# A graph network layer pair: three arrays of partial sums in place of four behind the accumulating scatters

## What was changed

The accumulating scatters of the 164 groups are numbered one after the other (c) and go to array c % 3; each waits for the scatter c - 3. Three arrays are cleared, in 150 transfers in place of 200. The table stage reads three arrays and adds three to the node features. The path for other inputs (`adding`, which the run does not take) keeps four.

```diff
+ACCS = 3
...
-                    if s.c < TG * g.NCLEAR:
-                        clear(s.c // TG, s.c % TG)
+                    if s.c < ACCS * g.NCLEAR:
+                        clear(s.c // ACCS, s.c % ACCS)
...
+            def settled_adding():
+                pool.wait_ge(so.s_cleared, 16 * ACCS * g.NCLEAR)
+                for group in range(NA, NG):
+                    k = group % NTO
+                    pool.wait_ge(s_idx, group + 1)
+                    for j in range(g.columns(group)):
+                        c = group * TG + j
+                        if c - ACCS >= NA * TG:
+                            pool.wait_ge(s_sc[(c - ACCS) % TG], ((c - ACCS) // TG + 1) * 16)
+                        pool.indirect_dma_start(g.acc_dram[c % ACCS][:, :], bass.IndirectOffsetOnAxis(ap=idx[k][:, j:j + 1], axis=0),
+                                                total[k][:, j, 0:F], None, compute_op=ALU.add).then_inc(s_sc[j], 16)
...
-                adding(NA)
+                settled_adding()
...
-                for j in range(3):
+                for j in range(ACCS - 1):
                     sp.dma_start(loaded[q % 4][:, j, :, :], pair_rows(g.acc_dram[j], q)).then_inc(s_sums[q % 4], 16)
...
-                pool.dma_start(loaded[q % 4][:, 3, :, :], pair_rows(g.acc_dram[3], q)).then_inc(s_sums2[q % 4], 16)
+                pool.dma_start(loaded[q % 4][:, ACCS - 1, :, :], pair_rows(g.acc_dram[ACCS - 1], q)).then_inc(s_sums2[q % 4], 16)
...
-                    pe.wait_ge(s_sums[q % 4], q // 4 * 48 + 48)
+                    pe.wait_ge(s_sums[q % 4], (q // 4 + 1) * 16 * (ACCS - 1))
...
-                for j in range(TG):
-                    ins = nc.tensor.matmul(bank, g.ident[:, :], loaded[q % 4][:, j, b % 2, :], start=False, stop=j == TG - 1)
+                for j in range(ACCS):
+                    ins = nc.tensor.matmul(bank, g.ident[:, :], loaded[q % 4][:, j, b % 2, :], start=False, stop=j == ACCS - 1)
```

## The computation

```python
edge_index = jnp.stack([src, dst])
h = jnp.maximum(_layernorm(x), 0.0)
# layer 0: the receiver is edge_index[0] = src, so receivers come in no order
e = shifted_softplus(edge_attr @ W1 + b1) @ W2 + b2
x = x + segment_sum(h[dst] * e, src, num_segments=N)
h = jnp.maximum(_layernorm(x), 0.0)
# layer 1: two relational convolutions over the same edges, per edge type
x = x + rgcn(relu(rgcn(h, ...)), ...)
```

## Baseline

| what | value |
|---|---|
| time, median of 3 runs | 7093.62 us |
| the profiled execution: time, span | 7082.16 us, 7080.5 us |
| GpSimd (POOL) busy | 5364.0 us, 76% |
| TensorE (PE) busy | 5120.9 us, 72% |
| VectorE (DVE) busy | 4703.0 us, 66% |
| plain scatters, L1605 | 1008, 967 ns each |
| accumulating scatters, L1620 | 653, 1594 ns each, begun from 1405.4 to 2643.8 us |
| reads of the arrays in the table stage, L1703 and L1718 | 147 and 49, begun from 2651.2 to 2769.0 us |
| mean DMA share from 1500 to 1900 us | 0.92 |

### Its profile

How to read it: one execution, slowest core, us unless ns; L and a number is a source line. 1 busy time by engine, 2 the same in 40 slices (tenths; PEclk the granted TensorE clock), 3 DMA queues, 4 the chain that set the end, 5 groups by cost and what they waited for, 6 DMA issues and landing times. The chain is left out here.

```text
span 7080.5 us, 129168 instructions
## 1 busy us (share of the span) xinstructions
PE 5120.9 (72%) x35587; PEld 4518.2 (64%) x35587; DVE 4703.0 (66%) x12212; ACT 2400.8 (34%) x4088; POOL 5364.0 (76%) x5119
## 2 busy tenths in 40 slices
PE   4887888788888867666766666666776666677666
PEld 4666666677776757666666556665666666666665
DVE  7777777666766755666666666666666666666666
ACT  4666666644444434222222222222111112111112
POOL 5777777788888885777777777776777777777776
PEclk9999999999999988778788887878778878777878
DMA  5777676598999976222222222222222222222222
GB/s 159 182 184 183 183 185 162 150 188 185 190 186 188 188 136 198 58 58 58 58 59 58 58 58 58 58 59 53 57 58 59 59 58 59 59 58 58 58 58 52
DMA packets 813555, 749.47 MB, mean 106 GB/s; under 512 B 124853, under 2 KB 716113, under 8 KB 812501
## 3 DMA queue, kind: packets, MB, share of 16 engines
q1 hardware_dynamic: 573540, 399.74, 22.1%
q0 software_dynamic: 237296, 340.25, 21.4%
q10 hardware_dynamic: 1974, 0.95, 0.1%
HBM read 574.58 MB, written 165.86 MB: 105 GB/s over the span
## 5 line engine op out<-in xcount | busy, mean ns | idle before, releaser
L2059 POOL DMA_INDIRECT got<-h_dram,etcol x3322 | 3233.1, 973 | 1042.7 <-issue 986.0
L2069 PE MATMUL bank<-share,got 128*128 128x128 f32 x6644 | 1705.4, 347 | 1335.9 <-DMA got<-h_dram,etcol 1328.0
L2159 DVE SCALAR_TENSOR_TENSOR hacc<-bank,hacc 128x256 f32 x3322 | 1409.6, 424 | 1469.2 <-PE bank L2070 881.9
L2069 PEld LDWEIGHTS bank<-share,got 128*128 128x128 f32 x6644 | 1317.4, 246 | 1510.6 <-DMA got<-h_dram,etcol 1495.2
L2070 PE MATMUL bank<-share,ones_f 128*128 128x128 f32 x6644 | 1614.9, 334 | 0.0
L2070 PEld LDWEIGHTS bank<-share,ones_f 128*128 128x128 f32 x6644 | 1332.2, 249 | 0.0
L1605 POOL DMA_INDIRECT msg_dram<-total,idx x1008 | 974.9, 967 | 333.0 <-issue 270.1
L1620 POOL DMA_INDIRECT acc_dram<-total,idx x653 | 1040.9, 1594 | 206.6 <-issue 195.9
L2102 ACT ACTIVATE rates<-hacc,tiny 128x1024 f32<-128x1024 f32 x196 | 225.0, 1148 | 2148.1 <-DVE hacc L2159 1720.3
L2139 DVE TENSOR_SCALAR share<-iota_f,dstcol 128x128 f32<-128x128 f32 x3322 | 755.1, 298 | 13.9 <-PEq L1644 8.1
L2113 ACT ACTIVATE hacc<-ones_f 128x2048 f32<-128x2048 f32 x196 | 374.6, 1911 | 1144.4 <-DVE umade L2170 1144.4
(11 more groups left out here) (258 smaller groups left out, 6861.2 us busy)
## 6 DMA issues: line engine op xcount, KB each, us to landing
edges<-in_edge_attr SPq DMA_DIRECT2D x415, 256.0 KB
unit<-msg_dram SPq DMA_DIRECT2D x616, 129.0 KB
got<-h_dram,etcol POOLq DMA_INDIRECT x3322
low<-rows_dram SPq DMA_DIRECT2D x164, 256.0 KB
win<-split_dram SPq DMA_DIRECT2D x416, 96.0 KB
low<-rows_dram SPq DMA_DIRECT2D x252, 128.0 KB
acc_dram<-zeros SPq DMA_DIRECT2D x200, 128.0 KB
made<-acc_dram SPq DMA_DIRECT2D x147, 128.0 KB, 3.5
```

The lines of the kernel that those rows point to most:

```text
L2059: pool.indirect_dma_start(got[k][:, j, :], None, g.h_dram[which][:, :], bass.IndirectOffsetOnAxis(ap=source[:, c:c + 1], axis=0)).then_inc ...
L2069: nc.tensor.matmul(columns[j][:, 0:P], got[k][:, j, :], hot[group % 2][:, j, :], start=True, stop=True)
L2159: v.scalar_tensor_tensor(to, columns[j].rearrange("p (a n) -> p a n", n=NARROW), 1.0, to, ALU.mult, ALU.add).then_inc(s_sum, 1)
```

## Timing with the edit

New time over old: 1.0027, so close to no change.

The kernel with three arrays takes 7106.61 us (median of 19 runs, 7096.32 to 7117.23), the kernel before 7088.88 us on the same chips (19 runs). The ratio is 1.0027, with a 95% interval of 1.002 to 1.0034: 17.7 us slower. The prediction was slower, but by about 100 us.

A forecast was written before the change was run, and what follows sets the result against it. The prediction took GpSimd's accumulating scatters, waiting for landings, to bound the changed stage. It summed 7094 + 120 (scatters) - 20 (table stage) - 5 (clears) to about 7190 us, range 7075 to 7300.

The forecast's parts named there:

- GpSimd sets the pace of the stage: Scatter stage, 1405 to 2644 us: GpSimd issues 653 accumulating scatters at a period of 1.90 us, which sets the pace.
- the slack that the change leaves: Scatter stage: a landing must come within 4.0 to 4.1 us after the earlier scatter left, in place of about 5.9.
- The step that failed: Scatter stage: landings read as about 5.0 and 5.9 us, then expected nearer 4.5 us, which three arrays do not hide.
- two rows of the timeline: Scatter stage: scatter at 2019.80 gave a landing of about 5.9 us, ScalarE's copy at 2016.77 one of about 5.0 us.
- The term: Scatter stage: waiting for nearer landings lengthens the period over 653 scatters and costs 120 us more.
- the sum: Scatter stage: issue, landing and gap divided by three arrays; landings nearer 4.5 us give a period of about 2.08 us.
- the strongest way to the other side: Scatter stage: ScalarE's wait misread by one scatter, or landings under 4.0 us; only gains remain, 7068 us. Chance of faster: 0.16.
- landings grow shorter as the stage slows: Scatter stage: the slower pace thins other traffic, so landings come nearer 4.5 us than 5.0.
- The gain in the table stage: Table stage: TensorE and the DMA engines lose a fifth of their work, some 20 us less.
- The second step that failed: Table stage: its time shrinks with the work of TensorE and the DMA engines, from about 120 to about 98 us.
- The fifty clears left out: First stage: fifty clears of 128 KB fewer lie on no wait that ends last; given 5 us.

## Review

### Why the prediction was right in direction and wrong in size

The main cause of the outcome: each accumulating scatter now waits for the landing of the scatter three before it, in place of four, and 77 of the 653 scatters start late for it. They cost 31.6 us of idle time on GpSimd and stretch the stage by 26.5 us. With four arrays kept and only that nearer wait added, the kernel took 7112.49 us against 7088.18, and the stage 1271.7 us against 1238.4.

That GpSimd sets the pace of the stage, at 1.90 us per scatter, was right, and so was the slack that the change leaves, 4.0 us after the issue of the earlier scatter. No other wait of GpSimd matters there: its idle time grew by 31.2 us, and nearly all of that stands before scatters that a landing released.

The step that failed is the length of a landing. It was taken as 5.0 to 5.9 us from two rows of the timeline, and then lowered to 4.5 us. The semaphore updates of all 653 scatters in the trace before give a median of 2.77 us after the end of the issue, with 64 over the slack of 4.0 us and none over 5.8. With a typical landing above the slack, every scatter would stall; with the typical landing below it, only the tail stalls, by 0.41 us each time. The term was forecast at +120 us and measured at +26.5. A slip in the sum is small beside that: (1.6 + 4.5 + 0.1) / 3 is 2.07 us and not 2.08, which makes about 110 us more and not 120.

Both rows were misread. ScalarE's copy that starts at 2016.77 us was matched with the scatter that ended its issue at 2011.74. Counting four scatters to a group from the first shows that it waits for the one that ended at 2013.59, which gives 3.2 us, not 5.0. The prediction named this, a reading one scatter off, as the strongest way to the other side, by which only the gains would remain and the kernel would take 7068 us. The typical landing was indeed short, as that rival has it; but neither the sum nor the rival gave a price to the tenth of the landings that exceed 4.0 us, and that tail (26.5 us) outweighs the gain of the table stage (4.8 us). And the scatter that starts at 2019.80 was said to be released by the landing of the one that ended at 2013.59, 5.9 us later. But its gap was 0.30 us, the gap of all the others, and ScalarE had seen that same landing by 2016.77. The semaphore update of that landing stands at 2016.66, 3.1 us after the issue. The name of a releaser on a gap of the usual length says nothing about when the landing came.

The prediction also let landings grow shorter as the stage slows. With three arrays they did not: the median stayed at 2.77 us while the DMA share between 1500 and 2600 us went from 0.91 to 0.89. With two arrays, where the stage is 27% longer and the share 0.73, the median was 2.37 us.

The gain in the table stage was forecast at 20 us and was 4.8 us. It was right that TensorE and the DMA engines were nearly full there. The second step that failed was to let the stage shrink with their work, to four fifths. With four, three and two arrays read, the reads began over 117.8, 113.0 and 111.9 us, while TensorE's busy share fell from 95% to 87% and 68% and the DMA share from 0.90 to 0.72 and 0.54. So a floor of about 112 us lies just below. The waits point to ScalarE and VectorE: ScalarE's wait for VectorE's normalisation grew from 3.9 to 23.7 us in 90 us as its wait for TensorE fell from 24.5 to 2.8. Neither is full, though: with two arrays VectorE was busy 59.3 and ScalarE 53.9 of 90 us, so it would be their turns of waiting for each other and not their work alone. No run changed these, so that the two set the floor is argued from the waits and not shown. With the table stage alone reading three arrays, the kernel took 7083.61 us against 7088.18; with the 24 us of the nearer wait alone this makes about 20 us more, near the 17.7 measured.

The fifty clears left out were given 5 us, and no run shows a gain from them. The accumulating scatters begin at 1404.1 to 1407.1 us in three executions with four arrays cleared, at 1404.2 with three and at 1406.5 with two.

### What to carry to other kernels

Before taking one of several buffers that are used in turn away, measure how the landings are spread against the slack that is left, over the whole stage and not from two rows: a median below the slack means that only the tail costs, and a median above it means that most steps do (with three arrays 77 of 653 gaps grew and cost 26.5 us, with two 401 and 335 us). Match a wait to its cause by counting instructions from the start of the stage, and take a releaser for a cause only where the gap is longer than the usual one. When two engines are full in a stage, look at the waits among the others before crediting a saving: here a fifth of the work bought 4% of the stage.

### What the runs showed of the hardware

An accumulating scatter of 128 rows of 512 bytes lands 1.6 to 5.7 us after its issue ends on GpSimd, with a median of 2.8 us at a DMA share of 0.91; with two arrays, at a share of 0.73 and a slower pace, the median is 2.4 us. What makes the tail, and which of share and pace shortens the median, was not tried.

The Trainium skill, page "DMA: Bandwidth & Descriptors", section "Anatomy of one DMA — SWDGE (gpsimd) path", gives about 2.0 us fixed plus the bytes over 436 GB/s for a DMA from GpSimd; for 64 KB that is an estimate of 2.15 us. The trace does not agree for these accumulating scatters: from the start of the issue to the landing, the shortest of the execution before took 3.2 us and the median 4.4 us.

Issuing the accumulating scatter takes GpSimd 1.55 us in the median, where the plain scatter of the first stage takes 0.96 us.
